# Where the in-between turns of the main part get their PSUM bank: the ring of the maxima or the banks of the scores

**Trace summary.** The page is one execution under the profiler, slowest core; times in us unless marked ns, Lnnn a source line. Parts: engine busy times, 40 slices in busy tenths (PEclk is TensorE's granted clock), DMA queues, the critical chain, the costliest instruction groups (busy, mean ns, idle before and its releaser), DMA issues.

```text
span 1512.2 us, 34954 instructions
## 1 busy us (share of the span) xinstructions
PE 1381.2 (91%) x12036; PEld 672.7 (44%) x12036; DVE 1177.5 (78%) x1898; ACT 1102.6 (73%) x2124; POOL 645.6 (43%) x983
## 2 busy tenths in 40 slices
PE   3899999999999897999999999999999999999995
PEld 1333333433339883333333333333333343334895
DVE  6888888888855347888888888888888888894541
ACT  2488877787775563888888888787878777777563
POOL 5224245542226683544464363223334543313753
PEclk8799999999999996999999999999999999999998
DMA  3654433432102326432333233333333333211234
GB/s 92 162 136 112 120 99 98 114 93 83 45 25 65 113 76 166 105 82 70 97 96 83 68 102 91 96 87 77 92 92 84 83 91 101 62 39 38 75 105 120
DMA packets 101485, 137.57 MB, mean 91 GB/s; under 512 B 29792, under 2 KB 72160, under 8 KB 101312
## 3 DMA queue, kind: packets, MB, share of 16 engines
q1 hardware_dynamic: 70768, 85.69, 19.9%
q0 software_dynamic: 24256, 45.31, 12.2%
q10 hardware_dynamic: 6288, 4.34, 1.0%
HBM read 79.05 MB, written 53.51 MB: 88 GB/s over the span
## 4 chain that ended last, share of the span: by engine, by line
PE 58%; DVE 29%; issue 6%; DMA 2%; POOL 2%; ACT 1%; SPq 1%; DVEq 0%; POOLq 0%; ACTq 0%
DVE maxima L1251 25%; PE banks L884 16%; PE banks L871 12%; PE banks L855 11%; PE banks L1610 4%; PE banks L1619 4%; PE banks L912 4%; PE banks L894 2%; PE banks L938 2%; PE banks L919 1%; DVE split L1259 1%; PE banks L954 1%; DVE stats L1329 1%; POOL by_token L1593 1%; DMA by_token<-work 1%
## 5 line engine op out<-in xcount | busy, mean ns | idle before, releaser
L1251 DVE TENSOR_REDUCE maxima<-banks 128x2 f32<-128x1024 f32 x768 | 924.1, 1222 | 158.4 <-PE banks L855 149.7
L1222 ACT ACTIVATE work<-banks 128x512 f32<-128x512 f32 x1536 | 829.7, 597 | 157.0 <-PE banks L871 142.3
L855 PE MATMUL banks<-K,Q 64*128 64x512 f32 x1536 | 569.6, 461 | 44.9 <-DVE maxima L1251 36.3
L871 PE MATMUL banks<-Q,K 64*128 64x512 f32 x1536 | 567.6, 451 | 0.5
L884 PE MATMUL banks<-work,V 128*18 128x256 f32 x6144 | 482.7, 387 | 1.5 <-ACT work L1222 0.8
L855 PEld LDWEIGHTS banks<-K,Q 64*128 64x128 f32 x1536 | 228.8, 190 | 200.1 <-DVE maxima L1251 135.6
L871 PEld LDWEIGHTS banks<-Q,K 64*128 64x128 f32 x1536 | 229.3, 186 | 177.7 <-ACT work L1222 126.2
L884 PEld LDWEIGHTS banks<-work,V 128*18 128x18 f32 x6144 | 103.4, 96 | 276.1 <-issue 201.6
L723 POOL TENSOR_TENSOR lo<-full,hi 128x512 fp32r<-128x512 f32 x40 | 51.1, 1278 | 246.3 <-ACT hi L1097 144.7
L1619 PE MATMUL banks<-w,work 128*128 x736 | 101.5, 282 | 0.8 <-ACT work L1653 0.6
L1673 DVE COPY work<-w 128x512 f32 x88 | 44.6, 508 | 70.4 <-PE banks L1610 57.3
(11 more groups left out here) (193 smaller groups left out, 1268.6 us busy)
## 6 DMA issues: line engine op xcount, KB each, us to landing
Q<-q_scratch SPq DMA_DIRECT2D x188, 128.0 KB, 2.6
K<-k_scratch SPq DMA_DIRECT2D x376, 64.0 KB, 2.4
Q<-zero_rows SPq DMA_DIRECT2D x182, 64.0 KB, 2.2
q_scratch<-hi POOLq DMA_DIRECT2D x40, 256.0 KB, 4.7
q_scratch<-lo POOLq DMA_DIRECT2D x40, 256.0 KB, 7.1
k_scratch<-hi POOLq DMA_DIRECT2D x20, 256.0 KB, 4.4
k_scratch<-lo POOLq DMA_DIRECT2D x20, 256.0 KB, 6.1
work<-sorted_x SPq DMA_DIRECT2D x76, 66.0 KB, 1.9
```

Of the source, the lines that this page charges most:

```text
L855: fill(nc.tensor.matmul(bank, q4[parts(j), n % SLOTS, j // 2, qt * P:(qt + 1) * P], k4[parts(j), n % SLOTS, j // 2, :], start=True, stop=T ...
L871: nc.tensor.matmul(scp[x % EXPS][:, :], k4[parts(j), n % SLOTS, j // 2, kt * P:(kt + 1) * P], q4[parts(j), n % SLOTS, j // 2, :], start=Tr ...
L1222: nc.scalar.activation(prob[:, kt, j ^ 1, :], scp[x % EXPS][:, :], ACT.Exp, scale=SCALE).then_inc(s.probs, 1)
L1251: nc.vector.tensor_reduce(c.maxima[:, at:at + 9:8], c.banks[:, k * S:(k + 2) * S].rearrange("p (m n) -> p m n", m=2), AX.X, ALU.max).then_ ...
```

**Timings so far.**

| what | value |
|---|---|
| median of 3 runs | 1513.51 us (1508.78 to 1514.99) |
| profiled execution, its own time | 1514.01 us |
| its span in the profile | 1512.2 us |
| mean granted clock of TensorE | 0.973 |
| TensorE matmul busy | 1381.2 us (91%) |
| VectorE busy | 1177.5 us (78%) |
| ScalarE busy | 1102.6 us (73%) |
| main part of stream 0, of stream 1 | about 52 to 425 us, about 592 to 1365 us |

**Computes.**

```python
x = x + 0.5 * ffn(layernorm(x), ...)     # label 0, batches 0 to 7
x = x + attn(layernorm(x), ...)          # label 1, first eight batches, with rotary positions
x = x + 0.5 * ffn(layernorm(x), ...)     # label 1, last eight batches
```

**Patch.** In the main parts (0 <= n < last) the turns of a group no longer take a place of the ring. Each takes one place of the round of the three score banks, between the scores of its step and those of the next, and always one, however many there are. `put_scored` gives these places; `scores` keeps the place of each score, and `score_release` what frees each place: an exponential, VectorE's count or ScalarE's. `bank_of` finds the bank of a turn. Inside the main parts the ring serves the maxima alone. In the opening and the tail all turns keep to the ring, with `put` as before. The order of the instructions on each engine stays the same.

```diff
@@ Plan
+                for j in range(J):
+                    self.scores.append(len(self.score_release))
+                    self.score_release.append(("exp", len(self.scores)))
                 self.group(n, kt)
...
+    def put_scored(self, names):
+
+        for name in names:
+            engine = CONSUMER[name[0]]
+            self.done[engine] += 1
+            self.filled += 1
+            self.turns[name] = Turn(len(self.score_release), 1, self.filled, engine, self.done[engine], True)
+            self.score_release.append((engine, self.done[engine]))
...
         self.groups[n, kt] = names
-        self.put(names)
+        if 0 <= n < self.last:
+            self.put_scored(names)
+        else:
+            self.put(names)
...
+        def bank_of(*name):
+
+            t = turns[name]
+            return scp[t.place % EXPS] if t.scored else ring[t.place % RING]
...
@@ tensor
+            def emptied(engine, done):
+                pe.wait_ge({"dve": s.freed, "act": s.evacuated, "exp": s.probs}[engine], done)
+
             def bank_for(*name):
                 t = turns[name]
-                for u in range(t.first, t.end):
-                    if u >= RING:
-                        engine, done = plan.release[u - RING]
-                        pe.wait_ge(s.freed if engine == "dve" else s.evacuated, done)
-                return ring[t.first % RING]
+                if t.scored:
+                    if t.place >= EXPS:
+                        emptied(*plan.score_release[t.place - EXPS])
+                else:
+                    for u in range(t.place, t.place + t.width):
+                        if u >= RING:
+                            emptied(*plan.release[u - RING])
+                return bank_of(*name)
...
             def score(n, kt, j):
                 x = (n * QT + kt) * J + (j ^ 1)
-                wait(pe, s.probs, x - EXPS + 1)
-                nc.tensor.matmul(scp[x % EXPS][:, :], k4[parts(j), n % SLOTS, j // 2, kt * P:(kt + 1) * P],
+                place = plan.scores[x]
+                if place >= EXPS:
+                    emptied(*plan.score_release[place - EXPS])
+                nc.tensor.matmul(scp[place % EXPS][:, :], k4[parts(j), n % SLOTS, j // 2, kt * P:(kt + 1) * P],
                                  q4[parts(j), n % SLOTS, j // 2, :], start=True, stop=True).then_inc(s.scores, 1)
```

More of the change, by code:

```diff
@@ L273, in load_outputs @@
                   c.by_token[b * S:(b + 1) * S, :].rearrange("(t p) d -> p t d", p=P)).then_inc(c.x_loaded[b], 16)
-Turn = namedtuple("Turn", "first end engine done")
+Turn = namedtuple("Turn", "place width end engine done scored")
 CONSUMER = {"max": "dve", "rows": "dve", "out": "dve", "gate": "dve", "z": "act", "q": "act", "qs": "act", "k": "act",
@@ L287, in __init__ @@
         self.turns, self.release = {}, []
+        self.filled, self.scores, self.score_release = 0, [], []
         self.done = {"dve": 0, "act": 0}
@@ L344, in put @@
             engine = CONSUMER[name[0]]
-            first = len(self.release)
+            place = len(self.release)
             self.done[engine] += width
-            self.turns[name] = Turn(first, first + width, engine, self.done[engine])
+            self.filled += width
+            self.turns[name] = Turn(place, width, self.filled, engine, self.done[engine], False)
             self.release += [(engine, self.done[engine])] * width
+    def put_scored(self, names):
[5 more added lines that the diff above has]
+            self.score_release.append((engine, self.done[engine]))
     def maxima(self, n):
@@ L1069, in evacuated @@
                 t = turns[name]
-                ins.then_inc(s.evacuated, t.end - t.first)
+                ins.then_inc(s.evacuated, t.width)
             def copy_out(n):
@@ L1150, in group @@
                     filled(act, kind, i)
-                    bank = ring[turns[kind, i].first % RING]
+                    bank = bank_of(kind, i)
                     if kind == "z":
@@ L1241, in freed @@
                 t = turns[name]
-                ins.then_inc(s.freed, t.end - t.first)
+                ins.then_inc(s.freed, t.width)
             def take_max(n, qt, half):
                 j = 2 * half
-                u = turns["max", n, qt, j].first
+                u = turns["max", n, qt, j].place
                 filled(dve, "max", n, qt, j + 1)
@@ L1267, in copy_rows @@
                 if n:
-                    bank = ring[turns["rows", n].first % RING]
+                    bank = bank_of("rows", n)
                     filled(dve, "rows", n)
@@ L1280, in normalise @@
                 filled(dve, "out", n)
-                turned = ring[turns["out", n].first % RING].rearrange("p (t j r) -> p t j r", t=QT, j=J)
+                turned = bank_of("out", n).rearrange("p (t j r) -> p t j r", t=QT, j=J)
                 rec = cols(c.recip, n // 2 % 2 * 2 * QT * J, 2 * QT * J).rearrange("p (t j o) -> p t j o", t=QT, j=J)
@@ L1295, in add_gate_bias @@
                 i = f - first_ffn
-                bank = ring[turns["gate", f].first % RING]
+                bank = bank_of("gate", f)
                 ins = nc.vector.tensor_tensor(
```

5 lines of the change are left out of this document (2 added, 3 removed).

**Predicted.** TensorE was taken to set the pace, with VectorE close behind. Terms 9.2 + 8.0 - 1.0 + 4.0 + 1.0 - 0.5 = 20.7 us off the profiled 1514.0 gave 1493.3, forecast as 1493 us, range 1480 to 1504.

**Outcome.** New time over old: 0.9819, so faster.

The changed kernel takes **1484.95 us** (median of 8 runs, 1480.34 to 1486.71), the kernel before 1511.30 beside it (8 runs, 1508.78 to 1514.99). The ratio is 0.9819, with a 95% interval of 0.9803 to 0.9834: 26.4 us, 1.8% by the ratio, against the 20.7 us of the forecast. Direction and range held, the size was a fifth too small.

The account below looks back on a forecast made before the run.

Parts of the forecast that it names:

- What bounds the kernel, and what holds PE at a group: Main parts: TensorE sets the pace; after a group the first maxima pair waits for a pair VectorE has just begun reducing.
- what can be won is PE's idle time: Main parts: the possible gain is TensorE's idle time, 20.7 + 35.5 us, nearly all spent waiting for VectorE's reductions.
- "rows" alone: Groups with only the transpose of the maxima: all 0.66 us of idling is won in 14 places, 9.2 us.
- the other waits: Waits ahead of the transposes of the maxima and of the output: 4.0 us won, between 0 and 6.6.
- their number stays about the same, so I price the instructions at zero: All engines: waits change but not in number, and no work is added or removed, so instructions cost nothing extra.
- "rows" and a second turn: Groups of the maxima's transpose plus z, a or n: second score waits for VectorE's copy; 50 x 0.16 = 8.0 us won.
- all keep this shift: Behind the held second score, the weighing and next half step also come 0.16 us earlier.
- "out" and a second turn: 38 groups with the output's transpose: second score waits for the normalisation, nothing at 30, +0.13 us at eight; -1.0 us.
- "out" alone: Six groups with only the output's transpose: the third score waits, mostly covering the normalisation; 1.0 us won, between 0.6 and 3.1.
- the last heads: Last two heads of each part, without maxima: eight groups each lose one release of 0.06 us, -0.5 us.
- Rival 3: Slower: 38 output groups expose the normalisation before the second score, 0.83 us each, 32 us, giving 1525; chance 0.06.
- The signs in the profile: Expected TensorE idle about 35 us in main parts; wrong if under 25, or scores wait over half a microsecond for normalisation.

Follow-up runs that it names:

- a first: Changed kernel with the attended tokens' turn put ahead of the maxima's transpose in groups holding just those two; 1473.47 us, 0.9741 of the kernel before.
- rows early: Changed kernel with the maxima's transpose ahead of the step's last weighing and its copy between VectorE's two reductions; 1466.98 us, 0.9702 of the kernel before.
- old waits back: Changed kernel with the maxima's transpose again waiting for its step's first reduction, twice where alone in its group; 1493.21 us, 0.9877 of the kernel before.

**Why the prediction was right, and where its sizes were not.**

*What bounds the kernel, and what holds PE at a group:* right. Nearly all of the gain lies in the main parts, and the waits for L1251 went: 1.8 us are left of L855's 26.3, and nothing of the "rows" and "out" waits in the main parts. But "what can be won is PE's idle time" is not a measure to count by: 38 us of it went, for some 25 us of time.

*"rows" alone, 9.2 us:* the mechanism right, the term too small. It is 0.97 us a group and not 0.66: 11.7 us in the twelve groups measured, 13.6 in 14. (In five of the 14 the transpose had waited 0.4 to 0.97 us for a reduction as well, which the forecast has under the other waits.) The step that failed is "their number stays about the same, so I price the instructions at zero", together with reading the loss from the idle column. The transpose itself started 0.25 us late in the ring, and the row of the weighing reached over the first part of that, so 0.17 us of it showed as idle time, put down to issue. The forecast left that out. Putting the two waits back costs 0.21 us a group, and 0.11 to 0.16 of it is the second wait, which a lone turn in a score bank does not have: the number of waits did not stay the same. The Trainium skill ("Perfetto Trace Analysis", "Per-instruction lifecycle: what the profiler-reported window actually captures") says that a matmul's end in a trace is estimated from its size and that waiting on semaphores lies outside its window; this trace fits, since the maxima matmul starts 0.21 us behind a transpose whose row is 0.28 long. Distances from start to start are safe from that.

*"rows" and a second turn, 8.0 us:* the mechanism right and shown at every step up to the held score (released 0.05 us behind the copy), but "behind that score stand the weighing of the values (L884) and the next half step, and all keep this shift" failed. The 0.16 us shrink to 0.03 to 0.07 where the score starts alone, because what follows it comes 0.10 us later than behind a pair. In 48 groups with z, n and a that is 2.3 us, 5.7 less than forecast. The twenty places of "rows" and a gained just this little though 0.85 us of waiting had vanished from sixteen of them. That was forecast, and the kernels with a first and with rows early show that the wait for the copy is what ate it.

*The other waits, 4.0 us:* the groups with a projection, which I had named there, won 4.4 us in 24.

*"out" and a second turn, -1.0, "out" alone +1.0, the last heads -0.5:* the last column won 1.9 us in 84 heads and, put into the score banks alone, 2.1 and 1.5, so the forecast's 0.0 for the first two was low by 2; the -0.5 was not measured by itself. Rival 3 did not come: the wait for the normalisation is 2.9 us in six places. But four of them are 0.62 us, at "out" alone near the ends of the parts, and I had named half a microsecond as a sign of error and "a few times by 0.1" as the size; for the 38 groups with a second turn, where it would have decided, the longest is 0.16. The second score behind them is held at eight, as forecast: it starts 0.87 us behind the first maxima matmul there and 0.34 at the others.

*The sum:* 11.7 + 0.8 + 1.5 + 4.4 + 1.9 = 20.3 us at the groups measured, 1.9 for the other two of "rows" alone, and 2.2 at the ends of the parts make 24.4 between the main parts of the first two profiles. The forecast had its two large terms wrong in opposite directions, 4.4 too low and 5.7 too high. That they nearly cancel is luck.

*The signs in the profile:* L871 idles for L1273 in 16 places and 9.3 us, not in some 50 and 15 to 25. The other 34 holds are there, but short enough to hide under the rows of the matmuls that still run, as at 680.00. For the same reason PE's idle time fell to 18 us and not to 35, below the 25 that I had called proof against the forecast. By that sign the forecast would have been called wrong, though the mechanism it was to test is there. A sign that counts idle time was the wrong kind for waits of 0.1 to 0.4 us.

**What to carry to other kernels.**

Turns that share a ring with the main stream make that stream wait for the reduction it has just started; give them a place in the buffer whose consumer is already done, and then look at where their own consumer stands in its engine's queue, since that is the next wait: here the one gave 26 us, the two together 44. Then look who is behind next: with either remedy a part of VectorE's lag came up again a few half steps or a head later. Measure a group by the distance from one start to the next, not by the idle column. And when a matmul that used to start as one of a pair is held and starts alone, count what its partner hid: most of a small gain goes there.

**What the runs showed of the hardware.**

A score and a maxima matmul, of 64 rows each, start together (711.36 and 711.37 with "rows" early), and the next two 0.34 us behind. The weighing follows such a pair after 0.32 us, and a score that starts alone after 0.42. From VectorE's end to the start of the matmul it releases the rows have 0.05 to 0.06 us in every kernel whose rows are shown, where the matmul has that one wait to come. The transpose of the maxima takes longer: with one wait for the first reduction it starts 0.10 us (old waits back) or 0.15 us (kernel before) behind its end, with two 0.26 us in both. The second of these waits is met by the same reduction, so 0.11 to 0.16 us is what a wait costs here that has nothing left to wait for. Why the first is 0.10 in one kernel and 0.15 in the other, the runs do not tell.
